# An int8 weight preparation inside an attention: one group moved to the opening, every group's rounding split over two engines, and the shift, the last queries and the first keys reordered

## The chip, the cores and the metric

The kernel runs on the 8 cores of one Trainium2 chip, the same program on each, without any exchange between them. The metric is the device time of the slowest core in microseconds. Each core has five engines with an instruction stream of their own: TensorE (PE, its weight loads PEld), VectorE (DVE), ScalarE (ACT), GpSimd (POOL) and SyncE (SP), which issues the DMAs here. They wait for one another through semaphores. Line numbers (L1307) are those of the kernel before; after the change the same instruction has another number.

## The reference

`x` has 4 batches of 256 tokens of 512 features, and `ctx_4096` 4 batches of 1601 context rows. Each core owns 128 tokens, half a batch. Four blocks are added to `x` one after the other, each on a layer norm of `x`:

```python
x = x + L0_xattn(ln(x), ctx)    # 32 heads of 16, 8 key heads, keys: context
x = x + L0_ffn(ln(x))           # routed low-rank experts, 64 experts, 16 chosen
x = x + L1_xattn(ln(x), ctx)    # 16 heads of 96, 4 key heads, keys: context and latents
x = x + L1_ffn(ln(x))           # int8: both sides rounded to whole numbers

def _quant_w(W):                # in L1_ffn, for Wg, Wu (1376x512) and Wd (512x1376)
    ws = jnp.maximum(jnp.max(jnp.abs(W), axis=1, keepdims=True) / QMAX, 1e-08)
    return jnp.clip(jnp.round(W / ws), -QMAX, QMAX), ws
```

The third block has 1857 keys (256 latents and 1601 context rows) in 15 tiles of 128, the last of 65 rows. The softmax over them subtracts a maximum.

## The kernel before, in words

The program runs the four blocks in turn. The change lies in the third, `attention1`, in the class `Int8Weights` that prepares the weights of the fourth while the third runs, and in one number of the fourth, `int8_ffn`.

**The second opening.** `attention1` first makes the queries of group 0 (36 products, L1705), then needs for each of 4 groups of heads the maximum of every query row over a first pass of scores. That pass is 16 "maximum products" a group (L1736), each of up to 512 keys, in three banks taken in turn, so product k waits for the reduction (L1617, VectorE) of product k-3. In the opening, the 16 of group 0 are interleaved with the keys of the latents (3 blocks of 12 products, L1694, one behind each of the first three maximum products), the queries of groups 1 to 3 (9 blocks of 12, L1705) and the value products (24, L1716). ScalarE copies each result to a high half (L1517, L1523, L1536) and VectorE makes the low half (`low`, L1607). Then VectorE makes the shift of the group: three small instructions (L1623, L1625, L1627) and TensorE turns it with the shift product (L1741, four instructions). Fillers (L1804) that compute nothing stand on TensorE before it (5) and after it (3).

**The key loop.** 60 steps e, 15 for each group. A step has on TensorE the score products of the next tile (L1759, 3), the products with the values of the tile two steps back (L1775, 8), and up to two maximum products of the next group. On ScalarE it has two exponentials (L1561, L1562) and on GpSimd the subtraction that makes the low half (L1477). The 16 maximum products of group g+1 lie in steps 0 to 9 of group g, its shift product in step 12. VectorE did the shift at the start of step 10.

**The int8 weights.** The three matrices are loaded as 16 groups: Wd as four of 128x1376 (n = 1), then Wg and Wu as five each of two tiles of 128x512 (n = 2) and one of 96x512 (n = 1). A group passes through five places: a load into one of three buffers (L1273); in step `begins[g]` VectorE's maximum, scale and reciprocal (L1307, L1310, L1312); one step later the rounding by multiply and add (L1320); three steps later TensorE's turn, transposes of eight or three blocks (L1361); two steps later ScalarE's placing (L1340). The 1376-wide groups begin in steps 0, 4, 8 and 12 and have two turns each. For n = 2 VectorE rounds the first tile and GpSimd the second, a step after. For n = 1 VectorE rounds all of it. Each engine runs in the order in which its code issues; there is no scheduler.

**The int8 layer.** TensorE runs 17 fillers (L1988), waits for the rounded input, transposes it (L1993) and makes the gate and up products (L1999, 24).

## Time and profile before

| | |
|---|---|
| three runs | 411.68, 411.82, 409.38 us, median 411.68 us |
| the profiled execution | 410.72 us |
| its span on the slowest core (core 6) | 408.9 us |
| spans of all cores | 406.6 to 408.9 us |
| busy: PE, DVE, ACT, POOL | 93%, 71%, 63%, 54% of the span |
| DMA | 31.01 MB, mean 76 GB/s |
| second attention and int8 layer | from 247.9 us to the end |

A span runs from the first to the last instruction of a core; the profiled execution's own time lies 1.8 us above it. A row of a timeline gives the start in us from the span's start, the busy time in us, the engine, the line, the operation, output and input, and the number of instructions merged in it. A bracket at its end gives the idle time of the engine just before, and what ended it. Names have no buffer numbers: `a_` is an attention, `f_` a feed-forward part, and `loan` holds the exponentials in the second attention. Some arrays are lent, so that the int8 weights appear as `a_wkv` and `hT`, and the queries' weights as `a_wo`.

### The profile page before, as it was taken

To read this page: it belongs to the slowest core of one execution; us is meant where nothing else is said; L and a number is where in the kernel's file an instruction comes from. 1 tells how busy PE (TensorE), PEld (TensorE's weight loads), DVE (VectorE), ACT (ScalarE), POOL (GpSimd) and SP (SyncE) were. 2 spreads that over 40 slices of the span, in tenths; PEclk is the share of its full clock that TensorE was granted. 3 is DMA by queue.
4 is the path that set the end of the run, shared out by engine and by line. 5 is a ranking of instruction groups with operands and counts; after the bars stand their busy time and mean duration, and the time that the engine had idled before them with its cause. 6 is when DMAs were issued, how large, how long until landed. Compare 5 with 4: busy or idle time off the path is not lost.

```text
span 408.9 us, 8226 instructions; the slowest of 8 cores (406.6 to 408.9 us)
## 1 busy us (share of the span) xinstructions
PE 379.1 (93%) x3317; PEld 190.9 (47%) x3317; DVE 289.1 (71%) x460; ACT 256.9 (63%) x390; POOL 222.3 (54%) x261
## 2 busy tenths in 40 slices
PE   5889989999999999999999999899979999999985
PEld 2444723233333333333335556764656666666433
DVE  3779687978797878784015646698978999950454
ACT  2754257876777777768763232536877897998232
POOL 4025034976966577654131385545667888888020
PEclk9998999999999999999999999999999999999989
DMA  7986761011120111210001125410232333201600
GB/s 189 314 169 158 108 187 52 2 52 53 33 72 24 30 53 54 57 46 2 2 3 51 53 73 160 156 28 2 69 94 74 112 99 109 73 0 28 166 0 26
DMA packets 15793, 31.01 MB, mean 76 GB/s; under 512 B 2095, under 2 KB 5449, under 8 KB 15721
## 3 DMA queue, kind: packets, MB, share of 16 engines
q1 hardware_dynamic: 15755, 30.48, 27.0%
q8 instruction: 26, 0.43, 0.4%
q14 instruction: 12, 0.10, 0.1%
...
## 4 chain that ended last, share of the span: by engine, by line
PE 56%; DVE 16%; ACT 15%; DMA 8%; issue 4%; SPq 1%; DVEq 0%; ACTq 0%
PE a_ps L790 10%; ACT a_p L496 8%; PE a_ps L807 7%; PE a_ps L749 5%; PE a_ps L776 5%; DMA a_v<-in_wq 5%; DVE a_mpart L1617 5%; PE a_ps L1759 5%; DMA hT<-in_norm_w 3%; PE a_ps L1775 3%; PE a_ps L831 3%; PE a_ps L811 2%; PE f_ps L1148 2%; PE f_ps L1999 2%; DVE f_wmax L1307 1%
## 5 line engine op out<-in xcount | busy, mean ns | idle before, releaser
L584 DVE TENSOR_REDUCE a_mpart<-a_ps 128x2 f32<-128x1024 f32 x96 | 113.7, 1220 | 18.9 <-PE a_ps L749 17.7
L496 ACT ACTIVATE a_p<-a_ps 128x1024 f32<-128x1024 f32 (+1 forms) x104 | 104.7, 1022 | 32.5 <-PE a_ps L776 30.8
L1477 POOL TENSOR_TENSOR loan<-loan 128x512 f16<-128x512 f32 (+1 forms) x60 | 71.4, 1202 | 25.6 <-ACT loan L1562 25.0
L790 PE MATMUL a_ps<-a_p,a_v 128*32 128x256 f32 (+1 forms) x832 | 66.2, 391 | 0.2 <-ACT a_p L496 0.2
L1759 PE MATMUL a_ps<-a_q,a_k 98*128 98x512 f16 (+1 forms) x180 | 48.9, 379 | 0.2
L1617 DVE TENSOR_REDUCE a_mpart<-a_ps 128x1 f32<-128x512 f32 (+1 forms) x64 | 38.5, 634 | 9.3 <-PE a_ps L1736 8.7
L1561 ACT ACTIVATE loan<-a_ps 128x512 f32<-128x512 f32 (+1 forms) x60 | 36.6, 610 | 12.3 <-PE a_ps L1759 11.6
L1775 PEld LDWEIGHTS a_ps<-a_v,loan 128*128 128x128 f16 (+1 forms) x480 | 36.6, 96 | 15.2 <-ACT a_wo L1551 2.0
L776 PE MATMUL a_ps<-a_q,a_k 64*128 64x512 f16 (+1 forms) x208 | 40.7, 388 | 0.9 <-ACT a_p L496 0.8
L1775 PE MATMUL a_ps<-a_v,loan 128*128 128x194 f16 (+1 forms) x480 | 40.4, 227 | 1.1 <-ACT a_wo L1551 0.6
L749 PE MATMUL a_ps<-a_k,a_q 64*128 64x512 f16 (+1 forms) x224 | 33.8, 334 | 4.2 <-ACT a_p L496 3.2
L1562 ACT ACTIVATE loan<-a_ps 128x512 f16<-128x512 f32 (+1 forms) x60 | 36.7, 612 | 0.0
...
L790 PEld LDWEIGHTS a_ps<-a_p,a_v 128*32 128x32 f32 (+1 forms) x832 | 16.4, 108 | 28.9 <-issue 26.6
L807 PE MATMUL a_ps<-hT,a_wkv 128*128 128x401 f16 (+1 forms) x144 | 28.5, 334 | 0.1
L776 PEld LDWEIGHTS a_ps<-a_q,a_k 64*128 64x128 f16 (+1 forms) x208 | 10.1, 94 | 37.7 <-issue 17.8
L1736 PE MATMUL a_ps<-a_k,a_q 96*128 96x512 f16 (+1 forms) x64 | 23.0, 362 | 2.6 <-ACT a_q L1523 1.4
L1759 PEld LDWEIGHTS a_ps<-a_q,a_k 98*128 98x128 f16 (+1 forms) x180 | 16.4, 99 | 11.8 <-ACT loan L1562 1.0
L1186 POOL TENSOR_SCALAR a_woT<-a_stage 128x512 f16<-128x512 f32 x12 | 7.6, 632 | 25.5 <-DMA a_stage<-in_wo 18.7
L807 PEld LDWEIGHTS a_ps<-hT,a_wkv 128*128 128x128 f16 x144 | 12.1, 97 | 16.6 <-issue 8.5
L1307 DVE TENSOR_REDUCE f_wmax<-f_raw 128x2 f32<-128x1024 f32 (+2 forms) x16 | 19.7, 1231 | 0.0
L749 PEld LDWEIGHTS a_ps<-a_k,a_q 64*128 64x128 f16 x224 | 9.8, 94 | 16.2 <-ACT a_p L496 12.8
...
## 6 DMA issues: line engine op xcount, KB each, us to landing
...
```

Of the source, the lines that this page charges most:

```text
L496: act.activation(p_buf[0:n, e % NP, :, :], psum[0:n, bank:bank + 2, :], ACT.Exp, scale=float(HD) ** -0.5).then_inc(s_exp, 1)
L584: ins = dve.tensor_reduce(parts[:, :, m], psum[:, bank:bank + 2, 0:ln], AX, ALU.max)
L749: ins = pe.matmul(psum[:, bank + s, i * ln:(i + 1) * ln], qm, km, start=True, stop=True, tile_position=(s * HALF, 0))
L776: ins = pe.matmul(psum[0:n, bank + s, :], k_tile[rows, g, t * P:t * P + n], q_tile[rows, g, h * COLS:(h + 1) * COLS], start=True, stop=Tru ...
L790: ins = pe.matmul(oT[row:row + VW, :], v_all[0:n, t, s * NG + g, :], p_buf[0:n, e % NP, s, r * QL:(r + 1) * QL], start=t == 0, stop=t == T ...
L807: ins = pe.matmul(psum[:, SPARE, 0:ln], wkv1[0][:, wp, c, m * P:(m + 1) * P], hT[:, xp, c, QL + a0:QL + a0 + ln], start=o == 0, stop=o == ...
L1477: pool.tensor_tensor(p16[0:n, buf, 1, :], p32[0:n, buf, :], p16[0:n, buf, 0, :], ALU.subtract).then_inc(s_plo, 1)
L1561: act.activation(p32[0:n, buf, :], src, ACT.Exp, scale=float(HD) ** -0.5)
L1562: act.activation(p16[0:n, buf, 0, :], src, ACT.Exp, scale=float(HD) ** -0.5).then_inc(s_exp, 1)
L1617: dve.tensor_reduce(mpart[:, r, n:n + 1], psum[:, bank, 0:KCH[n][1]], AX, ALU.max).then_inc(s_red, 1)
L1759: ins = pe.matmul(psum[0:n, e % NST, :], k1[0:rows, kp, g, t * P:t * P + n], q[0:rows, qp, g, :], start=o == 0, stop=o == len(PASSES) - 1)
L1775: ins = pe.matmul(psum[:, OT + b, at:at + parts * VW], p16[0:n, e % NP, pp, r * OWN:(r + 1) * OWN], v1[0:n, 0:parts, t, g, :], start=t == ...
```

## The change

- `AHEAD = 1`: the maximum, scale and reciprocal of int8 group 0 stand on VectorE before the first reduction of the second opening, not in step 0 of the loop. Its rounding is done by GpSimd alone, in two halves (`ahead_on_pool`), after the split of the output weights and before the loop.
- Every other group is rounded half by VectorE, half by GpSimd a step later, the groups with n = 1 now too: half the columns each. TensorE waits for both.
- In the opening VectorE's low half of the last queries (group 3) moves from between maxima 13 and 14 to behind the shift.
- In the loop VectorE does the shift at the end of step 9 instead of at the start of step 10, so that it stands ahead of the rounding where one is in step 9, which is so for group 2 alone.
- On TensorE the first block of key products stands ahead of the first maximum product. All further blocks move up by one place, and the 12 products of the first value tile are spread over five places instead of four.
- `int8_ffn` has 23 fillers before the transposes instead of 17.

```diff
--- before.py
+++ after.py
@@ -1201,6 +1201,7 @@
     ROUND = 1.5 * 2.0 ** 23 + BIAS
     NRAW, HB, EVERY = 3, 8, 3
     ROUNDED, TURN, PLACE = 1, 3, 2
+    AHEAD = 1
 
     def __init__(self, nc, stack, norm_w, Wg, Wu, Wd, pool16):
 
@@ -1297,39 +1298,43 @@
         dve.wait_ge(self.s_step, self.steps)
 
     def on_dve(self, dve, e):
-        if e in self.begins:
-            g = self.begins.index(e)
-            G = self.groups[g]
-            rows, tiles = G["rows"], slice(G["first"], G["first"] + G["n"])
-            if g == 0:
-                dve.wait_ge(self.s_pad, 1 + self.NRAW)
-            dve.wait_ge(self.s_raw[g % self.NRAW], 16 * (g // self.NRAW + 1))
-            self.step(dve, dve.tensor_reduce(self.wmax[0:rows, tiles],
-                                             self.raw_of(g).rearrange("p (t n) -> p t n", t=G["n"]), AX, ALU.max,
-                                             apply_absolute_value=True))
-            self.step(dve, dve.tensor_scalar(self.wscale[0:rows, tiles], self.wmax[0:rows, tiles], 1.0 / self.QMAX,
-                                             self.FLOOR, ALU.mult, ALU.max))
-            self.step(dve, dve.reciprocal(self.winv[0:rows, tiles], self.wscale[0:rows, tiles]))
-        if e - self.ROUNDED in self.begins:
+        if e in self.begins[self.AHEAD:]:
+            self.maximum(dve, self.begins.index(e))
+        if e - self.ROUNDED in self.begins[self.AHEAD:]:
             g = self.begins.index(e - self.ROUNDED)
             self.rounded(dve, g, 0).then_inc(self.s_wq, 1)
 
+    def maximum(self, dve, g):
+        G = self.groups[g]
+        rows, tiles = G["rows"], slice(G["first"], G["first"] + G["n"])
+        if g == 0:
+            dve.wait_ge(self.s_pad, 1 + self.NRAW)
+        dve.wait_ge(self.s_raw[g % self.NRAW], 16 * (g // self.NRAW + 1))
+        self.step(dve, dve.tensor_reduce(self.wmax[0:rows, tiles],
+                                         self.raw_of(g).rearrange("p (t n) -> p t n", t=G["n"]), AX, ALU.max,
+                                         apply_absolute_value=True))
+        self.step(dve, dve.tensor_scalar(self.wscale[0:rows, tiles], self.wmax[0:rows, tiles], 1.0 / self.QMAX,
+                                         self.FLOOR, ALU.mult, ALU.max))
+        self.step(dve, dve.reciprocal(self.winv[0:rows, tiles], self.wscale[0:rows, tiles]))
+
     def rounded(self, eng, g, n):
         G = self.groups[g]
-        part = self.raw_of(g)[:, n * G["width"]:(n + 1) * G["width"]]
-        return eng.tensor_scalar(part, part, self.winv[0:G["rows"], G["first"] + n:G["first"] + n + 1], self.ROUND,
-                                 ALU.mult, ALU.add)
-
-    def in_pairs(self, g):
-
-        return sum(G["n"] == 2 for G in self.groups[:g + 1])
+        half = G["n"] * G["width"] // 2
+        part = self.raw_of(g)[:, n * half:(n + 1) * half]
+        tile = G["first"] + (n if G["n"] == 2 else 0)
+        return eng.tensor_scalar(part, part, self.winv[0:G["rows"], tile:tile + 1], self.ROUND, ALU.mult, ALU.add)
+
+    def ahead_on_pool(self, pool):
+        for g in range(self.AHEAD):
+            pool.wait_ge(self.s_step, 3 * (g + 1))
+            for n in range(2):
+                self.rounded(pool, g, n).then_inc(self.s_wq1, 1)
 
     def on_pool(self, pool, e):
-        if e - self.ROUNDED - 1 in self.begins:
+        if e - self.ROUNDED - 1 in self.begins[self.AHEAD:]:
             g = self.begins.index(e - self.ROUNDED - 1)
-            if self.groups[g]["n"] == 2:
-                pool.wait_ge(self.s_step, 3 * (g + 1))
-                self.rounded(pool, g, 1).then_inc(self.s_wq1, 1)
+            pool.wait_ge(self.s_step, 3 * (g + 1))
+            self.rounded(pool, g, 1).then_inc(self.s_wq1, 1)
 
     def on_act(self, act, e):
         for k, (g, a, m) in enumerate(self.turns):
@@ -1349,8 +1354,8 @@
             if e == self.turn_at[k]:
                 G = self.groups[g]
                 rows = G["rows"]
-                pe.wait_ge(self.s_wq, g + 1)
-                wait(pe, self.s_wq1, self.in_pairs(g))
+                wait(pe, self.s_wq, g + 1 - self.AHEAD)
+                pe.wait_ge(self.s_wq1, g + 1 + self.AHEAD)
                 if k > 0:
                     pe.wait_ge(self.s_placed, k)
                 else:
@@ -1470,6 +1475,7 @@
             side.clear(pool)
 
             wo1.split(pool, range(wo1.IN_FFN, CO))
+            side.ahead_on_pool(pool)
 
             for e in range(NE):
                 n, buf = L.rows(e % T), e % NP
@@ -1654,23 +1660,26 @@
                 dve.wait_ge(s_vhi, t + 1)
                 low([value_piece(t)], L.sv).then_inc(s_vlo, 1)
 
+            for g in range(side.AHEAD):
+                side.maximum(dve, g)
             for k, turn in enumerate(opening[:JOBS]):
                 take([turn])
                 if k == 0:
                     queries(0)
                 if 2 <= k < 2 + L.NKT:
                     keys(k - 2)
-                if k >= 7 and (k - 7) % 3 == 0:
+                if k in (7, 10):
                     queries(1 + (k - 7) // 3)
             shift(0)
+            queries(G - 1)
             for t in range(TT):
                 values(t)
             for e in range(NE):
                 g, t = divmod(e, T)
-                if t == TS and g + 1 < G:
-                    shift(g + 1)
                 take([turn for turn in plan[e] if turn[0] != "A"])
                 take([turn for turn in plan[e - 1] if turn[0] == "A"])
+                if t == TS - 1 and g + 1 < G:
+                    shift(g + 1)
                 side.on_dve(dve, e)
             take(closing)
             dve.wait_ge(s_y, 1)
@@ -1780,21 +1789,23 @@
             query_ops = [(g, m, o) for g in range(G) for m in range(QPER) for o in range(len(OPS))]
             each = QPER * len(OPS)
             queries(query_ops[:each])
-            pe.wait_ge(s_qhi, 1)
 
             key_ops = [(m, o) for m in range(L.NKT) for o in range(len(OPS))]
             rest, per = query_ops[each:], len(OPS)
+            keys(key_ops[:per])
+            pe.wait_ge(s_qhi, 1)
             pe.wait_ge(late.s_low, len(late.tiles))
-            spread = L.NKT + len(rest) // per
+            spread = L.NKT - 1 + len(rest) // per
             for k, turn in enumerate(opening[:JOBS]):
                 if k == OF_CONTEXT:
 
                     pe.wait_ge(s_klo, L.NKT)
                 take_turn(turn)
-                if k < L.NKT:
-                    keys(key_ops[k * per:(k + 1) * per])
+                if k < L.NKT - 1:
+                    keys(key_ops[(k + 1) * per:(k + 2) * per])
                 elif k < spread:
-                    queries(rest[(k - L.NKT) * per:(k - L.NKT + 1) * per])
+                    at = (k - L.NKT + 1) * per
+                    queries(rest[at:at + per])
                 else:
                     values(0, OPS[len(OPS) * (k - spread) // (JOBS - spread):len(OPS) * (k + 1 - spread) // (JOBS - spread)])
             values(1, OPS)
@@ -1872,7 +1883,7 @@
         whole = lambda bank: psum[:, bank, :].bitcast(I16)
         low = lambda ap: ap.bitcast(F16)[:, 0::2]
         XT, UP, HT, Y = 6, 3, 1, (0, 7)
-        UNUSED, AHEAD = 7, (17, 16)
+        UNUSED, AHEAD = 7, (23, 16)
 
         s_out, s_pad, s_step = sem("out"), sem("pad"), sem("step")
         s_var, s_std, s_xq, s_xT, s_xTc = (sem(n) for n in ("var", "std", "xq", "xT", "xTc"))
```

VectorE at the end of the second opening and in the first steps of the loop. `a_mpart` takes the maxima, `a_negm` and `a_mm` are the shift, `f_wmax` to `f_winv` the int8 scale. Before:

```order
L1617 TENSOR_REDUCE a_mpart<-a_ps 128x1 x3
L1607 SCALAR_TENSOR_TENSOR a_q<-a_ps,a_q 96x384
L1607 SCALAR_TENSOR_TENSOR a_q<-a_ps,a_q 32x128 x3
L1617 TENSOR_REDUCE a_mpart<-a_ps 128x1 x2
L1623 TENSOR_REDUCE a_negm<-a_mpart 128x4
L1625 TENSOR_SCALAR a_mm<-a_negm 128x4
L1627 SCALAR_TENSOR_TENSOR a_mm<-a_negm,a_mm 128x4
L1607 SCALAR_TENSOR_TENSOR a_v<-a_ps,a_v 128x4x96 x2
L1617 TENSOR_REDUCE a_mpart<-a_ps 128x1
L1307 TENSOR_REDUCE f_wmax<-f_raw 128x1
```

With the change:

```order
L1623 TENSOR_REDUCE a_mpart<-a_ps 128x1 x5
L1629 TENSOR_REDUCE a_negm<-a_mpart 128x4
L1631 TENSOR_SCALAR a_mm<-a_negm 128x4
L1633 SCALAR_TENSOR_TENSOR a_mm<-a_negm,a_mm 128x4
L1613 SCALAR_TENSOR_TENSOR a_q<-a_ps,a_q 96x384
L1613 SCALAR_TENSOR_TENSOR a_q<-a_ps,a_q 32x128 x3
L1613 SCALAR_TENSOR_TENSOR a_v<-a_ps,a_v 128x4x96 x2
L1623 TENSOR_REDUCE a_mpart<-a_ps 128x1 x8
L1313 TENSOR_REDUCE f_wmax<-f_raw 128x1
```

The four instructions of the last queries stand behind the shift, and the first int8 maximum of the loop comes after eight reductions, not after one.

VectorE around the shift of group 1 (steps 8 to 13 of the loop), before:

```order
L1307 TENSOR_REDUCE f_wmax<-f_raw 128x1
L1310 TENSOR_SCALAR f_wscale<-f_wmax 128x1
L1312 RECIPROCAL f_winv<-f_wscale 128x1
L1617 TENSOR_REDUCE a_mpart<-a_ps 128x1 x2
L1320 TENSOR_SCALAR f_raw<-f_raw,f_winv 128x1376
L1623 TENSOR_REDUCE a_negm<-a_mpart 128x4
L1625 TENSOR_SCALAR a_mm<-a_negm 128x4
L1627 SCALAR_TENSOR_TENSOR a_mm<-a_negm,a_mm 128x4
```

With the change:

```order
L1313 TENSOR_REDUCE f_wmax<-f_raw 128x1
L1316 TENSOR_SCALAR f_wscale<-f_wmax 128x1
L1318 RECIPROCAL f_winv<-f_wscale 128x1
L1623 TENSOR_REDUCE a_mpart<-a_ps 128x1 x2
L1629 TENSOR_REDUCE a_negm<-a_mpart 128x4
L1631 TENSOR_SCALAR a_mm<-a_negm 128x4
L1633 SCALAR_TENSOR_TENSOR a_mm<-a_negm,a_mm 128x4
L1325 TENSOR_SCALAR f_raw<-f_raw,f_winv 128x688
```

The rounding, now of 688 columns, stands behind the three shift instructions.

GpSimd from the last piece of the output weights on, before:

```order
L1190 TENSOR_TENSOR a_woT<-a_stage,a_woT 128x512
L1477 TENSOR_TENSOR loan<-loan 128x512 x14
L1477 TENSOR_TENSOR loan<-loan 65x512
L1477 TENSOR_TENSOR loan<-loan 128x512 x4
L1320 TENSOR_SCALAR f_raw<-f_raw,f_winv 128x512
```

With the change:

```order
L1190 TENSOR_TENSOR a_woT<-a_stage,a_woT 128x512
L1325 TENSOR_SCALAR f_raw<-f_raw,f_winv 128x688 x2
L1483 TENSOR_TENSOR loan<-loan 128x512 x7
L1325 TENSOR_SCALAR f_raw<-f_raw,f_winv 128x688
L1483 TENSOR_TENSOR loan<-loan 128x512 x4
L1325 TENSOR_SCALAR f_raw<-f_raw,f_winv 128x688
L1483 TENSOR_TENSOR loan<-loan 128x512 x3
L1483 TENSOR_TENSOR loan<-loan 65x512
L1325 TENSOR_SCALAR f_raw<-f_raw,f_winv 128x688
```

Two halves of group 0 precede the first subtraction, and the first 15 steps hold one half each of groups 1, 2 and 3.

## Rows read from the trace of the kernel before

**Rows 1.** Spans: core, us from first to last instruction, mean granted TensorE clock

```profile
core 3: 408.4 us, clock 0.996
core 6: 408.9 us, clock 0.991
```

**Rows 2.** Timeline of core 6, TensorE in the second opening

```profile
257.91 0.39 PE L1736 MATMUL a_ps<-a_k,a_q 96*128 96x512 f16 x1 [1.42 <-ACT a_q L1523]
258.14 1.48 PE L1694 MATMUL a_ps<-hT,a_wkv 128*128 128x256 f16 x12
...
273.87 2.60 PE L1716 MATMUL a_ps<-a_wkv,hT 128*128 128x384 f16 x15
276.31 1.24 PE L1804 MATMUL a_ps<-hT 128*128 128x512 f16 x5
277.66 0.38 PE L1741 MATMUL a_ps<-id,a_mm 128*2 128x128 f16 x4
```

**Rows 3.** Timeline of core 6, VectorE in the second opening

```profile
258.34 0.69 DVE L1617 TENSOR_REDUCE a_mpart<-a_ps 128x1 f32<-128x512 f32 x1 [2.77 <-PE a_ps L1736]
...
274.11 1.48 DVE L1607 SCALAR_TENSOR_TENSOR a_q<-a_ps,a_q 96x384 f16<-96x384 f32 x4
...
277.35 0.17 DVE L1627 SCALAR_TENSOR_TENSOR a_mm<-a_negm,a_mm 128x4 f16<-128x4 f32 x1
```

**Rows 4.** Load of int8 group 0, core 6: duration ns, start us; then issue to landing

```profile
L1273 SPq DMA_DIRECT2D f_raw<-in_Wd x1: 328/328/328, 248.3 to 248.3; - x1
...
DMA to landing us min/median/max: 6.4/6.4/6.4
```

**Rows 5.** Timeline of core 6, VectorE in steps 8 to 13 of the loop

```profile
294.08 1.58 DVE L1307 TENSOR_REDUCE f_wmax<-f_raw 128x1 f32<-128x1376 f32 x1
...
297.28 0.93 DVE L1320 TENSOR_SCALAR f_raw<-f_raw,f_winv 128x1376 f32<-128x1376 f32 x1
298.32 0.93 DVE L1625 TENSOR_SCALAR a_mm<-a_negm 128x4 f16<-128x4 f32 x1
299.29 1.07 DVE L1627 SCALAR_TENSOR_TENSOR a_mm<-a_negm,a_mm 128x4 f16<-128x4 f32 x1
...
302.27 0.94 DVE L1320 TENSOR_SCALAR f_raw<-f_raw,f_winv 128x1376 f32<-128x1376 f32 x1
```

**Rows 6.** Timeline of core 6, GpSimd from the opening on

```profile
269.39 1.15 POOL L1190 TENSOR_TENSOR a_woT<-a_stage,a_woT 128x512 f16<-128x512 f32 x1
...
289.74 1.16 POOL L1477 TENSOR_TENSOR loan<-loan 128x512 f16<-128x512 f32 x1 [0.74 <-ACT loan L1562]
...
296.31 4.02 POOL L1477 TENSOR_TENSOR loan<-loan 128x512 f16<-128x512 f32 x3 [0.74 <-ACT loan L1562]
...
304.71 2.46 POOL L1477 TENSOR_TENSOR loan<-loan 65x512 f16<-65x512 f32 x2 [0.49 <-ACT loan L1562]
...
332.88 0.69 POOL L1320 TENSOR_SCALAR f_raw<-f_raw,f_winv 128x512 f32<-128x512 f32 x1
```

**Rows 7.** Timeline of core 6, TensorE: int8 turns and the shift product

```profile
291.74 0.61 PE L1361 MATMUL a_ps<-id,f_raw 128*128 128x128 f16 x8
...
298.27 0.62 PE L1361 MATMUL a_ps<-id,f_raw 128*128 128x128 f16 x8 [0.21 <-DVE f_raw L1320]
300.50 0.38 PE L1741 MATMUL a_ps<-id,a_mm 128*2 128x128 f16 x4 [1.61 <-DVE a_mm L1627]
...
306.54 0.61 PE L1361 MATMUL a_ps<-id,f_raw 128*128 128x128 f16 x8
```

**Rows 8.** Timeline of core 6, TensorE in the int8 layer

```profile
390.25 0.40 PE L1993 MATMUL f_ps<-id,a_woT 128*128 128x128 f16 x4 [1.28 <-DVE a_woT L1950]
391.34 6.43 PE L1999 MATMUL f_ps<-hT,f_xqT 128*128 128x512 f16 x24 [0.69 <-ACT f_xqT L1910]
```

**Rows 9.** Timeline of core 3, the same products

```profile
392.47 4.82 PE L1999 MATMUL f_ps<-hT,f_xqT 128*128 128x512 f16 x24 [0.69 <-ACT f_xqT L1910]
```

**Rows 10.** Windows, core 6: us, busy by engine, granted clock, DMA share, GB/s

```profile
391.30:394.60 3.30, 3.26 (x8) 1.19 (x9) 0.69 (x1) 0.54 (x1) 0.00 (x0) 0.50 0.00 0
```

## The prediction

> **What bounds the kernel now.** I read the spans of the cores first, then the chain of waits of the slowest core, then the timeline of each engine in the second attention and in what follows it, and last the landing of the first int8 load. The spans [rows 1] say that the time is that of the slowest of eight cores, and that core 3, only 0.5 us behind core 6, sees a higher granted clock. A gain that core 6 alone has is therefore worth at most 0.5 us in this execution.
>
> The edits touch three stages, and a different engine ends the waits in each.
>
> The second opening, up to the first shift product: VectorE reduces the maxima one behind the other. TensorE waits 1.42 us before the first maximum product, for ScalarE's copy of the queries [rows 2]. At the end both engines arrive together. The five fillers before the shift product start at 276.31; five of them take 1.24 us [rows 2], and with the last one's tail of 0.38 us taken off and four steps left that is 0.215 us each, so the next instruction can begin at 277.39. VectorE's last shift step ends at 277.35 + 0.17 = 277.52 [rows 3], and the product starts at 277.66 [rows 2].
>
> The first 13 steps of the key loop, up to the shift product of group 1 at 300.50, which waited 1.61 us for VectorE [rows 7]. Before it VectorE rounds int8 group 2 (0.93 us), then takes the two small shift steps, on 128x4 elements, in 0.93 and 1.07 us [rows 5]. The same two steps take 0.17 us at 277.35, where GpSimd has nothing to do [rows 3]. GpSimd runs three subtractions without a gap from 296.31 to 300.33 [rows 6], and the second small step ends at 299.29 + 1.07 = 300.36. So the small steps wait for whole GpSimd instructions, and so does GpSimd for VectorE: an instruction of this kind and shape takes 1.15 to 1.16 us alone (269.39 and 289.74), three would take 3.5 us and took 4.02 us [rows 6].
>
> The int8 layer: TensorE is idle 1.28 us between its 17 fillers and the transposes, and 0.69 us more before the products; then 24 products take 6.43 us on core 6, at a granted clock of 0.50 in their first 3.3 us, that is 1.2 GHz, and 4.82 us on core 3 [rows 8 to 10]. Cores 0, 1, 4, 5 and 6 show the long form, cores 2, 3 and 7 the short one, after nearly the same idle time.
>
> **The change part by part.** *Keys first.* Twelve key products take 1.48 us [rows 2]. They fill the hole of 1.42 us, but the first maximum product still needs the copied queries: it starts no earlier, and at most 0.1 us later. Taken: 0.
>
> *Maximum of group 0 in the opening.* One reduction of 1.58 us as for group 2 [rows 5] and two small steps like those of 0.17 us in rows 3, with the gaps between them 2.0 us in all. VectorE is idle for 2.77 us before its first maximum at 258.34 [rows 3], from 255.57 on. The data landed 6.4 us after the issue at 248.3, at 254.7 [rows 4], so 2.0 us end at 257.6. Cost 0. If that cover went, each us of a later landing beyond 0.8 us would delay the maxima by as much. Its two roundings on GpSimd come behind the last piece of the output weights, which ends at 269.39 + 1.15 = 270.5; at 0.69 us for 512 elements [rows 6] a half of 688 is 0.9 us, so they end at 272.3, before the loop even begins.
>
> *Last queries behind the shift.* VectorE's four corrections of the last queries (1.48 us [rows 3]) leave the path in front of the shift, which is then ready 1.5 us earlier. TensorE is not: maximum products 14 and 15 still wait for reductions, and 15 value products (273.87) and five fillers stand behind them [rows 2]. One value product moves ahead of product 14 (0.16 us, 2.60 us for 15 [rows 2]). The shift product starts at 277.39 - 0.16 = 277.23 instead of 277.66: gain **0.4**. The rest of the 1.5 us is idle time of VectorE. The moved corrections end at 277.5, ahead of the first score product that waits for them.
>
> *Halves.* Groups 1 to 3 were one rounding of 1376 elements on VectorE, 0.94 us undisturbed [rows 5]; now 688 on VectorE (0.2 us fixed plus half of the rest, 0.57 us) and 688 on GpSimd, one step later. In the loop VectorE loses group 0's 2.0 us and its rounding, so TensorE meets fewer late maxima and reaches the turn of group 1 about 0.5 us earlier than 291.74 [rows 7]. But that turn now waits for GpSimd's half, behind the subtraction of step 6, and GpSimd in turn is held by VectorE's half: the subtraction of step 6 stood at 289.74 [rows 6] and comes 0.4 us earlier (half a us of TensorE's, less ScalarE's share), 289.35 + 1.16, then VectorE's half 0.4 us and GpSimd's 0.9 us, end at 291.8. Taken: +0.1; ends -0.5 (no wait) and +0.5 (both halves in series after a late subtraction).
>
> *Shift ahead of the rounding.* On VectorE the order becomes maxima, shift, half rounding. TensorE's order decides what this is worth: the turn of group 2 stands in step 11, ahead of the shift product in step 12, and it waits for the rounding (it did, at 298.27, then the shift 1.61 us more [rows 7]). Both must still be done before the shift product. VectorE's shift starts at 297.28, where the rounding stood [rows 5]. Counted from the turn of group 1, VectorE asks for its first small step 297.48 - 291.74 = 5.74 us later, and GpSimd ends its subtraction 296.31 + 1.16 - 291.74 = 5.73 us later [rows 5 to 7]: a tie. If GpSimd goes on first with its new half, each of the three VectorE steps waits for one GpSimd instruction (0.9, 1.15 and 1.15 us), the rounding ends at 301.1 and the product starts at 301.65, 1.15 later. If VectorE gets in, it waits for two and the product starts at 300.5, as before. If none waited: 299.4, 1.1 earlier. Taken: **+0.5**, between the first two, since GpSimd has work without a gap there [rows 6]; ends -1.1 and +1.15. The port rule of the Trainium skill ("SBUF — State Buffer", the bullets on the shared port pair) says that VectorE and GpSimd lock it for a whole instruction, so that two halves on two engines don't overlap; by it the sum for the halves is the series above and not the parallel one. The trace agrees: a 128x4 step of 0.93 us.
>
> *Group 3.* Its GpSimd half comes behind the subtractions of steps 13 and 14. Two from 304.71 take 2.46 us [rows 6], so step 14 ends near 305.95 and the half at 306.85; TensorE asked at 306.54 without a wait [rows 7]. **+0.3**, ends 0 and +0.7. The two 96-row groups get a GpSimd part of 0.5 us; one falls into GpSimd's idle time, the other stands just before its turn: +0.1. In groups of two tiles nothing changes, and no other shift is moved past a rounding. DMAs keep their order; the fourth load waits for the same turns.
>
> *Six more fillers* before the int8 products: 6 x 0.215 = 1.3 us, which fills the idle 1.28 us up to the transposes at 390.25 [rows 8]. If the clock then stays at 2.4 GHz, the 24 products gain 6.43 - 4.82 = 1.6 us on a core that has the long form. Core 3 has nothing to gain there, and its 408.4 then is the slowest span: **-0.5** for this execution; ends 0 and -1.6. The Trainium skill ("TensorE: Matmul & The Clock Gate", Part 1) says that the same kernel differs between runs by the phase of the gate; by it a core could fall also behind full fillers. The trace agrees in so far as cores differ.
>
> **Sum.** 0 - 0.4 + 0.1 + 0.5 + 0.3 + 0.1 - 0.5 = +0.1 us. The profiled execution took 410.72 us (span 408.9 plus 1.8 around it), which gives **410.8 us**. Its own time is 1.0 below the median of the three runs and between their lowest and highest.
>
> **The rivals.**
> 1. *Work moved out of VectorE counts fully.* The small steps meet a free port (-1.1), no half is waited for (-0.5 at group 1, 0 at group 3), and the clock is kept on every core, the slowest having had the drop (-1.6). With the opening's -0.4: -3.6 us, 407.1 us. For it: the wait of 1.61 us is the longest of TensorE there. Against it: the turn ahead of the shift product. Chance 0.2.
> 2. *GpSimd becomes the bound (slower).* Place: the turns of groups 1, 2 and 3, each waiting for the half that is queued behind a subtraction. Price: +0.5, +1.15 and +0.7, with the opening -0.4, 96-row groups +0.1 and the clock drop still there (0): +2.05, 412.8 us. It decides when GpSimd's half starts later than TensorE asks. For it: GpSimd busy without a gap at 296 to 300. Against it: GpSimd is idle again from 300.33 and catches up. Chance 0.17.
> 3. *The shift reordering does nothing and the fillers neither.* -0.4 + 0.1 + 0 + 0.3 + 0.1 = +0.1 with the clock as it was: also 410.8; it differs from the forecast only in the traces, and is counted with it.
> 4. *The first load is late.* VectorE waits for group 0 with all maxima behind it; 2 us late would be 1.2 us at the first maximum: 412.0 us. Against it: 254.7 on core 6. Chance 0.05.
>
> **How the numbers follow.** Forecast 0.55, rival 1 0.2, rival 2 0.17, rival 4 0.05, the rest 0.03 for what I don't see. The forecast's own unknowns (-1.6 to +0.7 at the shift, the fillers and group 3) and the runs of the kernel before (409.38 to 411.82) give some 409.2 to 412.2; with half of rival 1 and most of rival 2 the range is 408.3 to 412.8. About 1%, 4.1 us, is what a measurement of this kernel tells from no change. Only rival 1 comes near to it: faster by more 0.12, within 0.85, slower by more 0.03.
>
> **What would show it.** In the changed kernel: the first shift product 0.4 us nearer to the first maximum product, with VectorE's last shift step over 1 us before it; the product of group 1 no more than 0.6 us nearer to the first one, and a turn of group 2 that waits for a rounding longer than the 0.21 us of now; the small steps still at about 1 us; a wait of the turns of groups 1 and 3 for GpSimd; no idle time before the int8 transposes, and 24 products in 4.8 us on all cores. I am wrong if the shift product of group 1 comes 1 us or more nearer to the first, or if the maxima start later than 0.2 us after the copied queries.

## The result, and the profile after

| | before | after |
|---|---|---|
| median of the runs | 411.0 us | 412.4 us |
| the profiled execution | 410.72 us | 411.59 us |
| spans of the cores | 406.6 to 408.9 us | 406.2 to 409.8 us |
| ratio to before, 95% interval | | 1.0038 [1.0026, 1.0051] |

The changed kernel is slower by 0.4%, about 1.6 us. The ratio leaves out three executions of the forty, of 427 to 454 us, in which one die showed a lower granted clock than the other. The forecast was no change (410.8 us, range 408.3 to 412.8): the time lies within the range, but that is luck. What the prediction called +0.1 us was a loss that can be measured, and the terms of its sum for the halves, the shift, the narrow groups and the fillers all missed, partly against one another.

Cores start the third block up to 4 us apart in both executions, and that difference arises ahead of the part that was changed. So I measure from a mark that all cores have, VectorE's last addition into x ahead of the third block. The rows of core 0 of the changed kernel, VectorE's timeline (start, busy time, engine, line, operation, output and input, count, and in brackets the idle time before and its releaser):

```profile
247.99 0.69 DVE L1073 SCALAR_TENSOR_TENSOR x_sb<-f_ps,x_sb 128x512 f32<-128x512 f32 x1 [1.90 <-PE f_ps L1120]
...
388.01 0.69 DVE L1686 SCALAR_TENSOR_TENSOR x_sb<-a_ps,x_sb 128x512 f32<-128x512 f32 x1 [3.89 <-PE a_ps L1845]
```

Between the two stand the four shift products S0 to S3 of TensorE (S0 at 278.18, S1 at 301.85). The stages, each the difference of two starts of such rows, from one profiled execution of each kernel; where cores differ, the lowest and the highest:

| stage, us | before | after |
|---|---|---|
| mark to S0 (opening) | 30.48 | 30.19 |
| S0 to S1 | 22.84 | 23.67 on four cores; 23.81 and 24.08 (three) on the others |
| S1 to S2 | 25.70; core 1 26.65 | 25.95 on three cores; 26.68 to 27.48 on five |
| S2 to S3 | 24.41 | 25.49 |
| S3 to the end of the attention | 34.72 | 34.72 |
| from there to the end | 21.8 on cores 2 and 3, 22.1 on core 7; 23.5 on five | 21.8 on seven, 22.4 on core 5 |
| mark to the end, core by core | 160.0 to 162.6 | 161.8 to 163.8 |

Up to the end of the attention the stages of one kernel agree to 0.04 us between cores, most of them to 0.02, as long as TensorE's clock does not drop. That makes a stage a much sharper measure than the whole time.

**The opening.** VectorE's first reduction and last shift step, then TensorE's fillers and S0, core 0 of the changed kernel:

```profile
259.21 0.69 DVE L1623 TENSOR_REDUCE a_mpart<-a_ps 128x1 f32<-128x512 f32 x1 [0.96 <-PE a_ps L1745]
...
276.52 0.17 DVE L1633 SCALAR_TENSOR_TENSOR a_mm<-a_negm,a_mm 128x4 f16<-128x4 f32 x1
```

```profile
277.01 1.24 PE L1815 MATMUL a_ps<-hT 128*128 128x512 f16 x5
278.18 0.38 PE L1750 MATMUL a_ps<-id,a_mm 128*2 128x128 f16 x4
```

**S0 to S1.** The changed kernel's TensorE, then VectorE, then GpSimd on core 0:

```profile
292.09 0.61 PE L1366 MATMUL a_ps<-id,f_raw 128*128 128x128 f16 x8 [0.17 <-issue]
...
297.74 0.68 PE L1784 MATMUL a_ps<-a_v,loan 128*128 128x194 f16 x8
301.30 0.62 PE L1366 MATMUL a_ps<-id,f_raw 128*128 128x128 f16 x8 [2.88 <-DVE f_raw L1325]
301.85 0.38 PE L1750 MATMUL a_ps<-id,a_mm 128*2 128x128 f16 x4
```

```profile
296.43 1.29 DVE L1623 TENSOR_REDUCE a_mpart<-a_ps 128x1 f32<-128x512 f32 x2
297.75 0.17 DVE L1629 TENSOR_REDUCE a_negm<-a_mpart 128x4 f32<-128x16 f32 x1
297.96 0.71 DVE L1631 TENSOR_SCALAR a_mm<-a_negm 128x4 f16<-128x4 f32 x1
298.70 1.08 DVE L1633 SCALAR_TENSOR_TENSOR a_mm<-a_negm,a_mm 128x4 f16<-128x4 f32 x1
299.70 1.54 DVE L1325 TENSOR_SCALAR f_raw<-f_raw,f_winv 128x688 f32<-128x688 f32 x1
```

```profile
296.67 1.15 POOL L1483 TENSOR_TENSOR loan<-loan 128x512 f16<-128x512 f32 x1 [0.74 <-ACT loan L1568]
297.80 0.84 POOL L1325 TENSOR_SCALAR f_raw<-f_raw,f_winv 128x688 f32<-128x688 f32 x1
298.60 2.26 POOL L1483 TENSOR_TENSOR loan<-loan 128x512 f16<-128x512 f32 x2
```

Read the ends. GpSimd's four instructions end near 297.8, 298.6, 299.7 and 300.86. VectorE's second shift step, third shift step and rounding end at 298.67, 299.78 and 301.24: the two steps within 0.1 us of the end of one GpSimd instruction, the rounding 0.4 us behind another. The rounding, which takes 0.58 us when nothing is in its way (303.15 on the same core), takes 1.54. GpSimd's half starts at 297.80, VectorE's first small step asks 0.16 us later, and it is so on all eight cores. TensorE has reached the turn of group 2 at 298.42 and waits 2.88 us there in one piece. In [rows 7] it waited 0.21 us at this turn and 1.61 at the shift product, with the turn's work in between. Now the shift has been ready since 299.78, 1.5 us before the turn could start, and it is of no use to anyone.

**The clock behind it.** Windows of core 2, TensorE's busy time first, its granted clock (PEclk) third from the end:

```profile
296.50:299.50 3.00, 0.19 (x3) 0.20 (x4) 2.96 (x4) 0.72 (x2) 2.38 (x3) 0.84 0.20 79
299.50:302.50 3.00, 3.00 (x18) 1.73 (x17) 2.14 (x4) 0.81 (x2) 0.00 (x0) 0.50 0.02 5
302.50:305.50 3.00, 3.00 (x22) 2.16 (x21) 0.00 (x0) 2.75 (x5) 1.15 (x1) 0.52 0.00 0
```

Three score products that take 0.82 us at 2.4 GHz take 1.46 us here (300.79 on core 2): the clock is at 1.2 GHz for some 6 us after the wait. I call this the half clock. It costs 0.4 us before S1 (24.08 against 23.67) and up to 1.5 us behind it (27.48 against 25.95). Five of eight cores show it behind S1. Before, one did.

**S2 to S3**, steps 27 to 42. VectorE's output steps of step 33 before (core 0):

```profile
336.16 0.53 DVE L1638 TENSOR_TENSOR a_wo<-a_wo 128x384 f32<-128x384 f32 x1
336.73 0.56 DVE L1640 TENSOR_TENSOR a_wo<-a_wo,a_rec 128x384 f32<-128x384 f32 x1
```

GpSimd's subtractions beside them, before:

```profile
336.82 2.60 POOL L1477 TENSOR_TENSOR loan<-loan 128x512 f16<-128x512 f32 x2 [0.74 <-ACT loan L1562]
```

The same steps after:

```profile
339.34 0.78 DVE L1644 TENSOR_TENSOR a_wo<-a_wo 128x384 f32<-128x384 f32 x1
340.15 1.42 DVE L1646 TENSOR_TENSOR a_wo<-a_wo,a_rec 128x384 f32<-128x384 f32 x1
```

GpSimd after, and then the first of TensorE's rows that waits:

```profile
339.24 0.48 POOL L1325 TENSOR_SCALAR f_raw<-f_raw,f_winv 96x256 f32<-96x256 f32 x1
340.00 2.59 POOL L1483 TENSOR_TENSOR loan<-loan 128x512 f16<-128x512 f32 x2 [0.28 <-ACT loan L1568]
```

```profile
344.89 0.31 PE L1745 MATMUL a_ps<-a_k,a_q 96*128 96x321 f16 x1 [1.04 <-DVE a_mpart L1623]
```

Before, VectorE's second output step asked at 336.73 and GpSimd's subtraction at 336.82: VectorE went first. After, GpSimd's new half (0.48 us) holds the first output step for 0.25 us, so the second asks at 340.15, behind GpSimd's subtraction of 340.00, and waits another 0.86. TensorE pays 1.04 us at a maximum product.

**The int8 layer.** The idle time ahead of the transposes [rows 8] is gone on core 0 and on six others (core 5 keeps 0.45 us of it), and the products run at the full clock on all cores:

```profile
387.81 5.13 PE L1999 MATMUL f_ps<-hT 128*128 128x512 f16 x23
392.78 0.39 PE L2004 MATMUL f_ps<-id,a_woT 128*128 128x128 f16 x4
...
393.85 4.82 PE L2010 MATMUL f_ps<-hT,f_xqT 128*128 128x512 f16 x24 [0.69 <-ACT f_xqT L1921]
```

### The profile page after: what moved, and what is told of

Its sections match the earlier page's. It is cut to its first block, busy times and chain, and to the rows that moved or that the text cites. A ratio compares the mean times of both kernels' runs of the same rounds, so it can differ in the third digit from the quotient of the medians.

```text
span 409.8 us, 8244 instructions; the slowest of 8 cores (406.2 to 409.8 us)
## 1 busy us (share of the span) xinstructions
PE 378.8 (92%) x3323; PEld 191.0 (47%) x3323; DVE 289.5 (71%) x459; ACT 256.8 (63%) x390; POOL 225.6 (55%) x268
## 3 DMA queue, kind: packets, MB, share of 16 engines
q1 hardware_dynamic: 15755, 30.48, 27.1%
## 4 chain that ended last, share of the span: by engine, by line
PE 60%; ACT 15%; DVE 14%; DMA 5%; issue 3%; SPq 1%; POOL 0%; DVEq 0%; ACTq 0%
PE a_ps L790 10%; ACT a_p L496 8%; PE a_ps L807 7%; PE a_ps L1768 5%; PE a_ps L749 5%; PE a_ps L776 5%; DMA a_v<-in_wq 5%; DVE a_mpart L1623 4%; PE a_ps L1784 3%; PE a_ps L831 2%; PE a_ps L811 2%; PE f_ps L1148 2%; PE a_ps L1845 2%; PE a_ps L1745 2%; DVE f_wmax L1313 1%
## 5 line engine op out<-in xcount | busy, mean ns | idle before, releaser
L1483 POOL TENSOR_TENSOR loan<-loan 128x512 f16<-128x512 f32 (+1 forms) x60 | 69.7, 1174 | 24.8 <-ACT loan L1568 24.5
L790 PEld LDWEIGHTS a_ps<-a_p,a_v 128*32 128x32 f32 (+1 forms) x832 | 16.4, 108 | 28.9 <-issue 26.6
```

The costliest lines, as they stand in the source:

```text
L790: ins = pe.matmul(oT[row:row + VW, :], v_all[0:n, t, s * NG + g, :], p_buf[0:n, e % NP, s, r * QL:(r + 1) * QL], start=t == 0, stop=t == T ...
L1483: pool.tensor_tensor(p16[0:n, buf, 1, :], p32[0:n, buf, :], p16[0:n, buf, 0, :], ALU.subtract).then_inc(s_plo, 1)
```

## Experiments

Stages are read as in the table above; an edit stands against the changed kernel unless said otherwise. Ratios are to the kernel before, measured beside each.

**1. The shift back behind the rounding.**

```diff
+                if t == TS and g + 1 < G:
+                    shift(g + 1)
                 take([turn for turn in plan[e] if turn[0] != "A"])
                 take([turn for turn in plan[e - 1] if turn[0] == "A"])
-                if t == TS - 1 and g + 1 < G:
-                    shift(g + 1)
```

> The changed kernel with one edit undone: VectorE does the shift again at the start of step 10 of a group, behind the rounding. Stages are named by the shift products S0 to S3 of the four groups. In the changed kernel S0 to S1 takes 23.67 us without a clock drop and 24.08 us with one, S1 to S2 25.95 and 27.4; before 22.85 and 25.70. Theory A (the shift ahead of the rounding makes the turn of group 2 wait 2.88 us in one piece, and the half clock follows that one piece): S0 to S1 falls to 22.9 to 23.1 us on every core, S1 to S2 to 25.7 to 25.9 on at least 7 of 8 cores, and the time is 1 to 2 us below the changed kernel. Theory B (GpSimd's half of the 1376-wide rounding is what costs, wherever the shift stands): S0 to S1 stays at or above 23.5 us and the half clock behind it stays on several cores. S2 to S3 stays at 25.5 us by both.

Measured: 409.2 us, ratio 0.9965 [0.9951, 0.998]. S0 to S1 22.02 us on all cores, S1 to S2 25.95 on all cores, no half clock, S2 to S3 25.49. TensorE's rows:

```profile
297.66 0.61 PE L1366 MATMUL a_ps<-id,f_raw 128*128 128x128 f16 x8 [0.60 <-POOL f_raw L1325]
298.85 0.38 PE L1750 MATMUL a_ps<-id,a_mm 128*2 128x128 f16 x4 [0.58 <-DVE a_mm L1633]
```

Theory A holds and by more than I gave it: I expected no better than 22.9, and it is 22.02. One line of the change was worth -1.65 us at S1 and up to 1.5 more of clock behind it. And this kernel, with the halves, has a shorter S0 to S1 than the kernel before, by 0.82 us: the halves and the move of group 0, which I had charged with +0.1 together, are a gain. The two waits add up to 1.18 us, against 1.82 [rows 7] and 2.88.

**2. The two 96-row groups whole again.** Their rounding on VectorE alone, the other groups in halves.

```diff
+    def halved(self, g):
+        G = self.groups[g]
+        return g < 1 or G["n"] == 2 or G["width"] > D
...
     def rounded(self, eng, g, n):
         G = self.groups[g]
-        half = G["n"] * G["width"] // 2
+        half = G["n"] * G["width"] // (2 if self.halved(g) else 1)
```

(GpSimd's part only where `halved` is true, and TensorE waits for as many.)

> The changed kernel with the two groups of 96 rows (group 9 and group 15, 512 columns) rounded whole by VectorE again, as before; all else as changed. Theory A (GpSimd's small half in step 33 moves the phase of the two engines on their port, so that VectorE's two output steps and everything behind them come late): S2 to S3 falls from 25.5 to 24.4 us on every core, the rest stays, and the time is 1.0 us below the changed kernel. Theory B (the later start of group 2 of heads, or the halves of the 1376-wide groups, leaves the engines in another order for the rest of the loop): S2 to S3 stays at 25.5 us.

Measured: 411.34 us, ratio 1.0018 [0.9998, 1.0037]. S2 to S3 24.41 us on all cores, all else as in the changed kernel (the half clock behind S1 on seven cores): theory A.

**3. Groups 1 to 3 whole again**, the shift still ahead of the rounding: `halved` is true for group 0, for n = 2 and for the narrow groups.

> The changed kernel with groups 1 to 3 (1376 columns) rounded whole by VectorE again; the shift still stands ahead of the rounding of group 2. Theory A (each small VectorE step waits for one GpSimd instruction, and GpSimd's half is one of the three): the shift comes 0.8 us earlier, the whole rounding ends 0.4 us later than a half, so the turn of group 2 still waits 2.3 to 2.9 us in one piece, S0 to S1 takes 23.2 to 23.7 us, and the half clock still follows on some cores. Theory B (the halves alone cost, and the shift ahead of the rounding is harmless or a gain): S0 to S1 is 22.85 us or less, and no half clock follows.

Measured: 410.51 us, ratio 0.9993 [0.9977, 1.001]. S0 to S1 22.25 us (core 2 22.59), S1 to S2 25.70 on four cores and 26.55 to 26.68 on four, S2 to S3 25.49. Neither theory: A expected 23.2 or more, B expected no half clock. Core 1, VectorE and then TensorE:

```profile
294.45 0.17 DVE L1634 TENSOR_REDUCE a_negm<-a_mpart 128x4 f32<-128x16 f32 x1
294.65 1.16 DVE L1636 TENSOR_SCALAR a_mm<-a_negm 128x4 f16<-128x4 f32 x1
295.85 0.17 DVE L1638 SCALAR_TENSOR_TENSOR a_mm<-a_negm,a_mm 128x4 f16<-128x4 f32 x1
295.93 0.93 DVE L1329 TENSOR_SCALAR f_raw<-f_raw,f_winv 128x1376 f32<-128x1376 f32 x1
```

```profile
296.92 0.62 PE L1371 MATMUL a_ps<-id,f_raw 128*128 128x128 f16 x8 [1.80 <-DVE f_raw L1329]
```

Without GpSimd's half VectorE waits for one GpSimd instruction, not three: the shift is ready at 296.02, and a whole rounding of 0.93 us ends sooner than a half that has to wait. The half is what fills GpSimd's gap, so that at every VectorE step a GpSimd instruction is already there.

**4. The loop of before, with the new opening and the 23 fillers** (edits 1 to 3 together).

> The changed kernel with the shift behind the rounding and with groups 1 to 3, 9 and 15 rounded whole by VectorE: what is left of the change is the opening (keys first, last queries behind the shift, group 0's maximum and rounding) and 23 fillers. Theory A (these parts are the gain, and the loop of the changed kernel only lost): opening to S0 30.2 us as in the changed kernel, S0 to S1 22.5 to 22.85 (VectorE has 3 us less to do in steps 0 and 1, which is mostly off the path), S1 to S2 25.7, S2 to S3 24.4, the 24 int8 products 4.82 us on all cores; the time is 1.5 to 2.2 us below the kernel before, ratio 0.995 to 0.9965. Theory B (the removal of drops in the int8 layer is made good elsewhere, since other cores are then the slowest): the ratio is 0.998 to 1.000.

Measured: 409.28 us, ratio 0.9952 [0.9929, 0.9975]; 30.19, 22.34, 25.70 (26.6 to 26.7 on cores 0, 4 and 5), 24.41, and 4.82 us for the 24 products on all cores. Theory A, with S0 to S1 0.16 better than expected: group 0 out of the loop is worth 0.50 us there (22.84 before). The last queries, which VectorE now makes behind S0, fall into the same stage and are not separated from it.

**5. Groups 1 and 2 in halves, shift behind, group 3 and the narrow groups whole.** `halved`: `g < 3 or G["n"] == 2`.

> The changed kernel with the shift behind the rounding, and with group 3 and the two 96-row groups rounded whole by VectorE; groups 1 and 2 stay in halves. Theory A (the parts add up by stage: halves of groups 1 and 2 are a gain as long as the shift stands behind the rounding, and each of the other halves is a loss of its own): opening to S0 30.2 us, S0 to S1 22.02, S1 to S2 25.70, S2 to S3 24.41 on every core, no half clock after S1, the 24 int8 products 4.82 us. That is 1.1 us below the kernel before on a core without a clock drop and 2.8 us on one with it: ratio 0.992 to 0.995. Theory B (the whole rounding of group 3, right behind the shift, brings the half clock after S1 back): S1 to S2 26.7 on some cores, ratio 0.995 to 0.9965.

Measured: 408.09 us, ratio 0.9932 [0.9908, 0.9956]; 30.19, 22.02, 25.71, 24.41. One core of eight shows the half clock (26.75). The parts add up by stage, as theory A has it.

**6. The long wait filled.** Twelve fillers ahead of the turn of group 2; TensorE still waits for the same rounding.

```diff
+                if e == 11:
+                    pe.wait_ge(side.s_placed, 4)
+                    for _ in range(12):
+                        pe.matmul(psum[:, SIDE, :], q[0:HD, 0, 0, 0:P], q[0:HD, 0, 0, 0:BANK], start=True, stop=True)
                 side.on_pe(pe, e)
```

> The changed kernel with 12 more filler products of TensorE (128x512, 2.6 us at the full clock) in step 11, ahead of the turn of group 2, in the 2.88 us in which TensorE waits there for the rounding; nothing else waits for them. Theory A (the half clock behind S0 to S1 is the consequence of that idle time alone): S0 to S1 23.67 us and S1 to S2 25.95 us on all 8 cores, so the slowest cores end 0.7 to 1.9 us earlier; the 2.88 us themselves stay, the work is not faster. Theory B (the drop has another cause, such as the phase of the throttle or the load of the step): five of eight cores still show S1 to S2 at 26.7 us or more.

Measured: 411.07 us, ratio 1.0008 [0.9987, 1.0029]. S0 to S1 23.67 and S1 to S2 25.95 us on all 8 cores. Core 2, TensorE's rows and one window:

```profile
296.61 2.77 PE L1836 MATMUL a_ps<-a_q 96*128 96x512 f16 x12
299.62 0.62 PE L1366 MATMUL a_ps<-id,f_raw 128*128 128x128 f16 x8 [0.24 <-DVE f_raw L1325]
300.17 0.38 PE L1750 MATMUL a_ps<-id,a_mm 128*2 128x128 f16 x4
```

```profile
299.50:302.50 3.00, 2.88 (x29) 1.97 (x30) 2.45 (x5) 1.74 (x4) 0.00 (x0) 1.00 0.03 5
```

The clock stays at 1.00 where it was 0.50, and the ratio is 0.3% below that of the changed kernel. So the half clock was the consequence of the idle time, and not a cause of it: theory A.

**7. The turn of group 2 behind the shift product on TensorE**; VectorE and GpSimd as in the changed kernel.

```diff
                 if e + NST - 1 < NE:
                     score(e + NST - 1)
+                if e == 12:
+                    side.on_pe(pe, 11)
...
-                side.on_pe(pe, e)
+                if e != 11:
+                    side.on_pe(pe, e)
```

> The changed kernel with TensorE's turn of group 2 moved from step 11 to behind the shift product and the score products of step 12; VectorE and GpSimd in the same order as in the changed kernel. Theory A (the shift ahead of the rounding fails because TensorE's turn stands ahead of the shift product and passes the rounding's wait on to it): the shift product starts right behind VectorE's second small step, 1.8 to 2.0 us earlier than in the changed kernel, so S0 to S1 takes 21.7 to 21.9 us, and the turn then waits 0.4 to 0.8 us; S1 to S2 is longer by what was only moved, 26.3 to 26.9 us. Theory B (GpSimd's port is the loss by itself, in whatever order TensorE asks): S0 to S2 together, 49.62 us in the changed kernel without a drop, stays within 0.3 us.

Measured: 409.79 us, ratio 0.9964 [0.9945, 0.9984]. S0 to S1 21.75 us, S1 to S2 26.09 (one core 27.54), together 47.84 in place of 49.62.

```profile
298.55 0.38 PE L1750 MATMUL a_ps<-id,a_mm 128*2 128x128 f16 x4 [1.51 <-DVE a_mm L1633]
298.87 0.82 PE L1768 MATMUL a_ps<-a_q,a_k 98*128 98x512 f16 x3
299.93 0.62 PE L1366 MATMUL a_ps<-id,f_raw 128*128 128x128 f16 x8 [0.24 <-DVE f_raw L1325]
```

Theory A at S1, though the turn waits only 0.24 us where I expected 0.4 to 0.8. What I had taken for moved behind it (26.3 or more) was for the greater part not needed there either. The same three waits of VectorE cost 1.78 us less once TensorE asks for things in the order in which they are made.

**8. 23 fillers alone**, in the kernel before.

> The kernel before with 23 instead of 17 fillers in the int8 layer, and nothing else. Theory A: the 24 products take 4.82 us on all cores, the stages up to the int8 layer stay as before (30.47, 22.85, 25.70, 24.42, 34.71 us), and cores that had the long form end 1.7 us earlier; the slowest core is one of them in most executions, but then one without it, so the ratio to before is 0.996 to 0.999. Theory B (the fillers delay the transposes): from x_sb to the products more than 5.9 us, ratio 1.000 or above.

Measured: 410.56 us, ratio 0.9976 [0.9956, 0.9997]. 4.82 us for the 24 products on all cores, 5.84 from the end of the attention to them, all other stages as before but for the half clock behind S1, here on cores 3 and 7 (26.65 and 26.69): theory A. The gain of a core that had the drop is 1.7 us, that of the time 1.0, with an interval of 0.1 to 1.8.

**9. GpSimd's subtractions of steps 8 to 12 cut to one column.**

```diff
-                pool.tensor_tensor(p16[0:n, buf, 1, :], p32[0:n, buf, :], p16[0:n, buf, 0, :],
+                cols = 1 if 8 <= e <= 12 else p32.shape[2]
+                pool.tensor_tensor(p16[0:n, buf, 1, 0:cols], p32[0:n, buf, 0:cols], p16[0:n, buf, 0, 0:cols],
```

> The changed kernel with GpSimd's subtractions of steps 8 to 12 cut to one column of 512, so the low halves of the exponentials of those steps are not made; every instruction and every wait stays. Theory A (each of VectorE's two small shift steps and its half rounding waits for one whole GpSimd instruction): the small steps take 0.17 us each in place of 0.71 and 1.08, the half rounding 0.58 in place of 1.54 unless it meets GpSimd's half; the turn of group 2 waits less than 1 us in place of 2.88, S0 to S1 takes 21.3 to 21.9 us in place of 23.67, and no half clock follows. Theory B (the small steps are long for another reason, such as their own dependence on one another): 0.7 to 1.1 us each as before, S0 to S1 above 23 us.

Measured: 409.43 us, ratio 0.9947 [0.9923, 0.997]; S0 to S1 21.27 us, S1 to S2 25.95 on all cores. Core 0:

```profile
295.96 0.20 DVE L1632 TENSOR_SCALAR a_mm<-a_negm 128x4 f16<-128x4 f32 x1
296.19 0.17 DVE L1634 SCALAR_TENSOR_TENSOR a_mm<-a_negm,a_mm 128x4 f16<-128x4 f32 x1
296.27 0.57 DVE L1325 TENSOR_SCALAR f_raw<-f_raw,f_winv 128x688 f32<-128x688 f32 x1
```

0.20, 0.17 and 0.57 in place of 0.71, 1.08 and 1.54: 2.39 us of VectorE's time were waits for GpSimd. Theory A.

**10. Group 9 alone whole.** `halved`: `g != 9`.

> The changed kernel with only group 9 (96 rows, its GpSimd half in step 33) rounded whole by VectorE; group 15 stays in halves. Theory A (one half of 0.48 us in step 33 makes VectorE lose the race for the port at its two output steps, and that alone is the 1.08 us): S2 to S3 24.41 us, and S3 to the end of the attention stays at 34.72 us. Theory B (the loss is spread over both small groups): S2 to S3 between 24.6 and 25.3, or the next stage shorter than 34.7.

Measured: 411.23 us, ratio 0.9989 [0.9964, 1.0015]. S2 to S3 24.42 us, S3 to the end of the attention 34.72. Theory A: one instruction of 0.48 us in step 33 is the whole 1.08 us, and the other narrow group costs nothing.

**11. Keys behind the maximum products again.**

```diff
-            keys(key_ops[:per])
             pe.wait_ge(s_qhi, 1)
...
-                if k < L.NKT - 1:
-                    keys(key_ops[(k + 1) * per:(k + 2) * per])
+                if k < L.NKT:
+                    keys(key_ops[k * per:(k + 1) * per])
```

(and the value products over four places)

> The changed kernel with TensorE's key products behind the first three maximum products again, and the value products of the first tile over four places, as before. Theory A (keys first fill time in which TensorE waits for ScalarE's copy anyway, and only the value product moved ahead of maximum product 14 counts): opening to S0 30.33 to 30.37 us in place of 30.19, with 30.47 before; the first maximum product at the same distance. Theory B (keys first are the whole gain of the opening): 30.47 us. Theory C (they bring nothing): 30.19 us.

Measured: 412.14 us, ratio 1.0014 [0.9985, 1.0043]; mark to S0 30.30 us on all cores, between the theories' values and nearest to A. Keys first, with the value product that this moves, are worth 0.11 of the 0.29 us. The other 0.18 has no run of its own. The rows put it down to the last queries behind the shift: the shift product came 1.35 us after the start of the fillers [rows 2] and comes 1.17 after it in the changed kernel and in this one, since it no longer waits for VectorE.

**12. The shift ahead, the roundings of groups 1 to 3, 9 and 15 whole, and the turn of group 2 behind the shift product** (edits 2, 3 and 7).

> Openings and fillers of the changed kernel, groups 1 to 3, 9 and 15 rounded whole by VectorE, the shift ahead of the rounding, and TensorE's turn of group 2 behind the shift product and the score products of step 12. Theory A (the shift ahead of the rounding is worth something once neither GpSimd's half nor TensorE's turn stands in its way): with the whole rounding VectorE's last shift step ended 17 us and 0.2 us after the end of the maxima and 1.45 us before the shift product started, so S0 to S1 falls from 22.25 us (same kernel with the turn in step 11) to 20.8 to 21.0 us; the turn then hardly waits, so S0 to S2 is 47.1 to 47.3 us where the kernel before takes 48.55 and the sum by stages of the best version so far 47.73; TensorE's idle time before S1 is 1.0 us in one piece, and no half clock follows; S2 to S3 24.41. Ratio to before 0.990 to 0.994. Theory B (what is gained at S1 is given back at the turn, since the rounding still ends when it ended): S0 to S2 47.7 to 48.0 us.

("17 us and 0.2 us after the end of the maxima" is a slip of the pen: VectorE's last shift step ended 1.6 us after the maxima there and 1.45 us before the shift product.)

Measured: 407.49 us, ratio 0.9907 [0.9873, 0.994]. S0 to S1 20.95 us, S1 to S2 25.71, S2 to S3 24.41, no half clock on any core.

```profile
297.62 0.38 PE L1755 MATMUL a_ps<-id,a_mm 128*2 128x128 f16 x4 [1.04 <-DVE a_mm L1638]
297.94 0.82 PE L1773 MATMUL a_ps<-a_q,a_k 98*128 98x512 f16 x3
298.60 0.61 PE L1371 MATMUL a_ps<-id,f_raw 128*128 128x128 f16 x8
```

Theory A, and better than it: S0 to S2 is 46.66 us, where I expected 47.1 to 47.3. The turn waits for nothing, and with the turn in step 11 TensorE had stood still 0.50 us more, at the second turn of group 2, for ScalarE's placing of the first (experiment 3, `[0.50 <-ACT a_wkv L1350]` at 300.79 on core 1); that is gone too. This version beats both kernels. From the mark to the end it takes 157.7 to 157.9 us, 2.2 us less than the kernel before without a clock drop and 3.9 us less than on a core with the long form of the int8 products. Its interval and that of experiment 5 overlap, but by stages it is 1.07 us shorter on every core without a clock drop.

## Why the prediction was right or wrong

Measured parts in us, from differences between kernels that differ in the one part, where the line says nothing else:

| term | predicted | measured |
|---|---|---|
| keys first, with one value product moved | 0, and within the -0.4 below | -0.11 |
| last queries behind the shift | -0.4 with the value product | -0.18, by the rows |
| group 0's maximum in the opening | 0 | 0, by the rows: 0.96 us of idle time left |
| group 0 out of the loop, with the last queries in it | -0.5 | -0.50 |
| halves of groups 1 and 2, shift behind | +0.6 (with the line above: +0.1) | -0.32 |
| shift ahead of the rounding | +0.5 | -0.09 with whole roundings, +1.65 with halves |
| group 3 in halves | +0.3 | +0.25 |
| narrow groups in halves | +0.1 | +1.08, all of it group 9 |
| half clock at S1 | not in the sum | up to +0.4 before S1 and +1.5 behind it, on five cores |
| six more fillers | -0.5 on the slowest core | -1.7 on five cores |

Without any clock drop the change costs -0.28 + 0.83 + 0.25 + 1.08 = +1.88 us, and that is the difference of the shortest "mark to the end", 161.8 to 160.0. With a drop it is 162.6 to 163.8 against 161.7 (core 1, with two drops, 162.6), so +0.9 to +2.1: the drop has moved from the int8 layer, where it cost 1.7, to S1, where it costs 0.7 to 1.9.

**Right in the main: the opening.** The maximum of group 0 ran at 256.29, ahead of the first reduction, with 0.96 us of idle time left of the 2.77 [rows 3], and GpSimd's two halves at 270.40. VectorE's last shift step ended at 276.69, 1.5 us before the product. The gain was 0.29 and not 0.4. The shift product comes 1.17 us after the start of the five fillers (277.01 to 278.18), where I had worked out 1.08, and the fillers themselves start 0.10 us earlier from the mark, not 0.16.

**Right: the place and the mechanism at S1, wrong: the value.** I named the three branches and took the middle, "+0.5, between the first two". The branch that came true is the one I had written out as GpSimd going first, each of three VectorE steps waiting for one GpSimd instruction. It was priced from the turn of group 1 on, at +1.15. Measured so, S1 comes 9.76 us behind that turn (292.09 to 301.85), 1.00 more than before (291.74 to 300.50 [rows 7]). The failed step is to call a tie and then to take a mean of its two outcomes: the time that I took could not occur. Nor was it a toss-up in the changed kernel: GpSimd is first by 0.16 us on all eight cores. With +1.15 in place of +0.5 the sum is +0.75. The narrow groups add 1.0 to that, and of what is left the halves (-0.9) and the half clock (up to 1.9 on a core) stand against one another. The reason that I gave, GpSimd "has work without a gap there", spoke for the first branch alone, and the half added there made the gap smaller still.

**Wrong: the halves.** My step was that group 1's turn would come late, for GpSimd's half. It does, by 0.34 us and not 0.6: from S0 to that turn it is 13.92 us with the halves (experiment 1) and 13.58 without (experiment 4), both on core 0. What I left out is the gain at group 2 with the shift behind: VectorE's half rounding is 0.57 in place of 0.93 us [rows 5] and TensorE's two waits are 1.18 in place of 1.82. 0.34 - 0.64 is the -0.32, but for 0.02.

**Wrong: the narrow groups**, mis-sized tenfold. I priced GpSimd's half by its own length and by whether its own turn waits for it. The cost came in at another instruction, an output step of VectorE that lost the port by 0.15 us and then waited 0.86.

**Wrong: no look at what a longer wait does to the clock.** I wrote the drop into rival 2 only as one that stays in the int8 layer. The rows gave a warning: 1.28 and 0.69 us of idle time close together were followed there by half the clock on five cores [rows 8 to 10], and the branch with GpSimd first makes one wait of more than that. Experiment 6 shows cause and effect.

**Right in direction: the fillers.** They took the drop from all five cores. The gain of the time by them alone (experiment 8) is 1.0 us, not 0.5: I had counted it in one execution, from its slowest core to its second.

Neither of my two signs of being wrong came, S1 nearer by 1 us or a late start of the maxima: they watched for a gain and for the load, and none for a loss. Of the rivals, number 1 stood against the change for a good reason, though its sum of gains was within reach: experiment 12 comes to 407.49 us where rival 1 had 407.1, with the roundings whole and one turn moved. Number 2 has the measured sign and nearly its time, but not its account: of its prices that of group 2's turn came nearly true (1.00 of 1.15), group 1's by two thirds (0.34 of 0.5), group 3's by one third (0.25 of 0.7), the clock drop in the int8 layer was not there, and the rest of the loss it had not named.

The port rule of the Trainium skill ("SBUF — State Buffer", the bullets on the shared port pair) says also who wins: whichever instruction starts first keeps the pair to its end. The trace agrees at step 33: 336.73 against 336.82 before, 340.15 against 340.00 after. From VectorE's start to the end of GpSimd's instruction it is 0.38 us at the first output step and 1.0 at the second (with 1.15 for one subtraction); of these 0.25 and 0.86 show as longer steps. I had used the rule for the halves' overlap only. The Trainium skill ("TensorE: Matmul & The Clock Gate", Part 1) says also that a kernel's slow products vary from run to run with the phase of the gate. The trace agrees: the same 2.88 us was followed by the half clock on five, seven, six and six cores of eight (after, experiments 2, 10 and 11); what decides it in one core and not in another no run shows. It did not come behind full fillers, as I had thought it might: with 23 of them the 24 products took 4.82 us on all eight cores of all 13 kernels.
